# A graph network on one core: the eight largest groups counted in the second layer, and two kinds of load moved to ACT's queue

## What was changed

The groups are numbered anew. The first layer counts groups 8 to 199 instead of 0 to 191. Step k of the second layer counts group 7 - k first, in the place of its first group, and then eleven of the groups 200 to 287 instead of twelve of 192 to 287. So group 0 comes in the last step. Adding the sums of a step takes two additions instead of one. Beside that, ACT's queue now issues the passing of the table of entries (which tells the first tile and the number of visits of each group) and the 15 later loads of stored counts; SP's queue keeps the first such load. SP thereby no longer waits for the table's or the row sums' semaphores between its loads of indices and edge data. PE waits for the counts buffer later within a group, after it has read the group's entry.

```diff
--- before.py
+++ after.py
@@ -78,6 +78,7 @@
 assert all(v % 2 == 0 for v in VTS + (VT1,)) and NTILE < VISIT and VISIT * (NTILE + 1) < 2 ** 24
 
 
+OWN = CB - 1
 SLOTS = ((), (), (0, 1, 2), (3, 4, 5), (6, 7), (), (8, 9), (10, 11))
 assert sum(SLOTS, ()) == tuple(range(CB))
 
@@ -320,6 +321,7 @@
         sums_loaded = sem("sums_loaded")
         rows_done = sem("rows_done")
         rows_added = sem("rows_added")
+        rest_added = sem("rest_added")
         parts_first = sem("parts_first")
         left_made = sem("left_made")
         parts_second = sem("parts_second")
@@ -344,6 +346,15 @@
         def body_at(start, b):
             return nc.s_assert_within(start + b, 0, NBODY - 1,
                                       skip_runtime_bounds_check_because="b ends at NBODY - start")
+
+        def late_group(k, i):
+
+            return k * OWN + (NSTEP + NW0 + i - 1) if i else NSTEP - 1 - k
+
+        def load_sums(engine, at):
+
+            engine.dma_start(stored_sums.rearrange("p i a n -> p i (a n)"),
+                             counts_d[bass.ds(at, CB), :, :].rearrange("w p c -> p w c")).then_inc(sums_loaded, 16)
 
         def group(ap, g):
             return ap[:, bass.ds(g * GT, GT)]
@@ -424,12 +435,6 @@
 
             for u in range(RING):
                 load_pair(0, 0, u, True)
-            sp.wait_ge(win_made, NWG)
-            for h in range(NWG):
-                sp.dma_start(win_d[h * NH:(h + 1) * NH].rearrange("(p a) -> p a", a=1), win_i[0:NH, h:h + 1])\
-                  .then_inc(win_stored, 16)
-            sp.wait_ge(win_stored, 16 * NWG)
-            sp.dma_start(win_row[:, :], win_d.rearrange("(a n) -> a n", a=1)).then_inc(win_loaded, 16)
             with sp.Fori(1, NBODY) as b:
                 for u in range(RING):
                     load_pair(b, b, u, False)
@@ -443,14 +448,10 @@
 
             sp.dma_start(count_n[:, :], acc[0:1, 1, 0:N_PAD].rearrange("a (p t) -> a p t", t=NT)).then_inc(counts_moved, 16)
 
-            def load_sums(at):
-                sp.dma_start(stored_sums.rearrange("p i a n -> p i (a n)"),
-                             counts_d[bass.ds(at, CB), :, :].rearrange("w p c -> p w c")).then_inc(sums_loaded, 16)
-
             sp.wait_ge(counts_moved, 16)
             for i in (0, 1):
                 sp.wait_ge(c_stored[i], 16 + 16 * (NW0 // 2))
-            load_sums(0)
+            load_sums(sp, 0)
 
             t1 = table1.rearrange("(p t) d -> p t d", t=NT)
             for g in range(NG):
@@ -471,18 +472,10 @@
 
             for u in range(RING):
                 load_indices(0, u, None)
-            sp.wait_ge(rows_done, 1)
-            load_sums(CB)
             with sp.Fori(1, NSTEP) as k:
                 for t in range(2 * RING):
                     b = k * 2 + (t // RING - 1)
                     load_indices(b, t % RING, b)
-                    if t == 1:
-                        sp.wait_ge(rows_done, k * 3 - 1)
-                        load_sums(k * (2 * CB))
-                    if t == 5:
-                        sp.wait_ge(rows_done, k * 3 + 1)
-                        load_sums(k * (2 * CB) + CB)
             with sp.Fori(LBODY, bodies) as b:
                 for u in range(RING):
                     load_indices(b, u, b)
@@ -618,6 +611,15 @@
                 if since >= 2:
                     message(n - 4, u % 2)
 
+            def pass_entries():
+
+                act.wait_ge(win_made, NWG)
+                for h in range(NWG):
+                    act.dma_start(win_d[h * NH:(h + 1) * NH].rearrange("(p a) -> p a", a=1), win_i[0:NH, h:h + 1])\
+                       .then_inc(win_stored, 16)
+                act.wait_ge(win_stored, 16 * NWG)
+                act.dma_start(win_row[:, :], win_d.rearrange("(a n) -> a n", a=1)).then_inc(win_loaded, 16)
+
             def store_counts(b, u):
 
                 n = b * RING + (u - RING)
@@ -632,6 +634,8 @@
             def sweep(s, counted):
                 for u in range(RING):
                     pair_step(s * NBODY, u, u)
+                if counted:
+                    pass_entries()
                 with act.Fori(1, NBODY) as b:
                     for u in range(RING):
                         pair_step(s * NBODY + b, u, RING)
@@ -672,16 +676,30 @@
                 act.activation(parts[:, g % 2, :, 0, :], nodes[:, g * GT:(g + 1) * GT, :], ACT.Copy).then_inc(parts_first, 1)
 
 
-            def move_counts(k):
-                for i in range(CB):
+            def move_counts(k, which):
+                for i in which:
                     act.wait_ge(c_built, k * CB + (NW0 + i + 1))
                     act.activation(own_sums[:, i, :, :].rearrange("p a n -> p n a"),
                                    p_c[i % 2].rearrange("p (n a) -> p n a", a=TP)[:, :, 0:NT], ACT.Copy).then_inc(c_moved, 1)
 
-            move_counts(0)
-            with act.Fori(1, NSTEP) as k:
-                act.wait_ge(rows_done, k * 3)
-                move_counts(k)
+            def step(k, last):
+
+                act.wait_ge(rows_done, k * 3 + 1)
+                load_sums(act, k * (2 * CB) + CB)
+                move_counts(k, sum(SLOTS[:5], ()))
+                if not last:
+                    act.wait_ge(rows_done, k * 3 + 2)
+                    load_sums(act, k * (2 * CB) + 2 * CB)
+                move_counts(k, sum(SLOTS[5:], ()))
+
+            act.wait_ge(rows_done, 1)
+            load_sums(act, CB)
+            move_counts(0, range(CB))
+            act.wait_ge(rows_done, 2)
+            load_sums(act, 2 * CB)
+            with act.Fori(1, NSTEP - 1) as k:
+                step(k, False)
+            step(NSTEP - 1, True)
 
 
             for g in range(NG):
@@ -760,11 +778,12 @@
             seen = pe.alloc_register("seen")
             pe.reg_mov(seen, 0)
 
-            def count_edges(win, to, hots, keys, tiles, half):
+            def count_edges(win, moved, to, hots, keys, tiles, half):
 
                 entry = pe.value_load(win_row[0:1, bass.ds(win, 1)], min_val=0, max_val=VISIT * (NTILE + 1) - 1)
                 visits = nc.s_assert_within((entry // VISIT + (tiles - 1)) // tiles, 1, MAX_VISITS,
                                             skip_runtime_bounds_check_because="the entry's form")
+                pe.wait_ge(c_moved, moved)
                 pe.matmul(to[:, 0:2], zeros[:, 0:P], zeros[:, 0:2], start=True, stop=False, skip_group_check=True)
                 with pe.Fori(0, visits):
                     used = pe.snap(seen, min_val=0, max_val=NWIN * MAX_VISITS * 2)
@@ -779,8 +798,7 @@
 
             def count_early(b, u):
 
-                pe.wait_ge(c_moved, b * RING + (u - RING + 1))
-                count_edges(b + (u * LC - 1), p_c0, hot_src0, hot_key0, VTS[u], VH)
+                count_edges(b + (u * LC - 1 + NSTEP), b * RING + (u - RING + 1), p_c0, hot_src0, hot_key0, VTS[u], VH)
 
             def pair_step(b, u, since, window=None):
                 n = b * (2 * RING) + 2 * u
@@ -851,8 +869,7 @@
 
             def count_late(k, i):
 
-                pe.wait_ge(c_moved, k * CB + (NW0 + i))
-                count_edges(k * CB + (NW0 + i), p_c[i % 2], hot_src1, hot_key1, VT1, VH1)
+                count_edges(late_group(k, i), k * CB + (NW0 + i), p_c[i % 2], hot_src1, hot_key1, VT1, VH1)
 
             def row_sums(to, sums):
                 for a in range(NT):
@@ -1150,7 +1167,7 @@
                 blk = b * (2 * RING) + 2 * u
                 n = s * NB + blk
                 if counted:
-                    window_hots(window_entry(b + (u * LC - 1), VTS[u]), hot_src0, hot_key0, src_b0, key0, VTS[u], VH)
+                    window_hots(window_entry(b + (u * LC - 1 + NSTEP), VTS[u]), hot_src0, hot_key0, src_b0, key0, VTS[u], VH)
                 if since >= 2:
                     messages(n - 4, s, b if u >= 2 else b - 1, (u - 2) % RING)
                 if since >= 3:
@@ -1289,25 +1306,29 @@
                 dve.wait_ge(c_stored[i], 16 + 16 * (NW0 // 2))
             dve.sem_inc(rows_added, 1)
 
-            def add_rows(p_rows, done, at, blocks):
+            def add_stored(l, done, blocks):
 
                 dve.wait_ge(rows_done, done + 1)
                 dve.wait_ge(acc1_added, blocks)
-                to = acc[:, 0, bass.ds(at, CROW)]
-                dve.tensor_tensor(to, p_rows, to, ALU.add).then_inc(rows_added, 1)
-
-            def add_stored(l, done, blocks):
-                add_rows(p_stored, done, l * CROW, blocks)
+                to = acc[:, 0, bass.ds(l * CROW + NSTEP * CW, CROW)]
+                dve.tensor_tensor(to, p_stored, to, ALU.add).then_inc(rows_added, 1)
 
             def add_own(k, done, blocks):
-                add_rows(p_own, done, k * CROW + NLB * CROW, blocks)
+
+                dve.wait_ge(rows_done, done + 1)
+                dve.wait_ge(acc1_added, blocks)
+                rest = acc[:, 0, bass.ds(k * (OWN * CW) + (NSTEP + NW0) * CW, OWN * CW)]
```

(6 more changed lines are left out.)

## What the kernel has to compute

```python
dst = (6250 * uniform(200000) ** 2).astype(int32)     # then sorted; src is sorted along with it

# first layer, h = relu(layernorm(x)), a message for every edge
ef  = (relu(edge_attr @ We1 + be1) @ We2 + be2) * sigmoid(edge_weight @ Wt + bt)
msg = relu(concat([h[src], ef]) @ Wn1 + bn1) @ Wn2 + bn2
x   = x + h + segment_sum(msg, dst)

# second layer, h = relu(layernorm(x)), no work on an edge beside the sum
agg = segment_sum(h[src], dst)
x   = x + relu(relu((h + agg) @ W1 + b1) @ W2 + b2)
```

## Baseline

| what | value |
|---|---|
| time, median of 3 runs | 2948.9 us (2948.85 to 2953.81) |
| the profiled execution: its own time, its span | 2942.76 us, 2941.0 us |
| busy share of the span: PE, DVE, ACT, POOL | 83%, 67%, 34%, 70% |
| the chain that ended last: POOL, PE, "issue", DVE | 36%, 25%, 18%, 11% |
| POOL's indirect transfers (L533) | 2080, 2032.6 us busy, mean 977 ns |
| one-hot keys of the first layer (L1121, DVE, nodes) | 1280 tiles, 453.4 us busy |
| count products of the first layer (L774, PE, nodes) | 1280, mean 405 ns |
| count products of the second layer (L774, PE, arena) | 384, mean 525 ns |
| loads of stored counts (SP's queue) | 16, 2940 KB each |

### Profiler output for the unedited kernel

One profiled execution on the slowest core, in us unless ns is written; L12 is line 12 of the kernel. 1 busy time (PEld: TensorE's weight loads), 2 busy tenths in 40 slices (PEclk: granted clock), 3 DMA queues, 4 the chain that ended last, 5 costly groups with the idle time before them and its releaser, 6 DMA issues.

```text
span 2941.0 us, 56604 instructions
## 1 busy us (share of the span) xinstructions
PE 2437.6 (83%) x14584; PEld 1525.3 (52%) x14585; DVE 1961.3 (67%) x4114; ACT 996.6 (34%) x1000; POOL 2056.8 (70%) x2104
## 2 busy tenths in 40 slices
PE   4488999888988889988889988888846888877787
PEld 2244555555555555545555555555533666655564
DVE  6898887777777777777767776676575333344443
ACT  3133444444444444444444444444342111111111
POOL 3557777777777777777777777777706577777772
PEclk9799999999999999999999999999865787777788
DMA  5234454445544445544445545554424454455542
GB/s 201 77 106 145 153 153 150 150 151 156 156 151 150 150 151 155 156 153 151 150 151 156 160 151 151 159 157 151 114 71 140 135 161 146 134 161 160 161 119 76
DMA packets 229237, 424.69 MB, mean 144 GB/s; under 512 B 82703, under 2 KB 141584, under 8 KB 229072
## 3 DMA queue, kind: packets, MB, share of 16 engines
q1 hardware_dynamic: 126770, 222.59, 21.7%
q0 software_dynamic: 74752, 153.23, 20.9%
q10 hardware_dynamic: 27648, 48.18, 4.5%
HBM read 364.35 MB, written 59.43 MB: 144 GB/s over the span
## 4 chain that ended last, share of the span: by engine, by line
POOL 36%; PE 25%; issue 18%; DVE 11%; DVEq 5%; DMA 4%; SPq 1%; POOLq 1%; ACT 0%; ACTq 0%
POOL big L533 36%; PE ps L859 9%; PE ps L774 4%; PE ps L734 4%; DVE nodes L1121 2%; PE ps L743 2%; PE ps L754 2%; DMA big<-table,idx 2%; DVE arena L1121 2%; DVEq L1055 2%; PE ps L726 1%; PE ps L848 1%; DVE nodes L1118 1%; DVEq L1101 1%; DVEq L1121 1%
## 5 line engine op out<-in xcount | busy, mean ns | idle before, releaser
L533 POOL DMA_INDIRECT big<-table,idx x2080 | 2032.6, 977 | 762.5 <-issue 641.3
L612 ACT ACTIVATE big<-big 128x1024 f32<-128x1024 f32 x196 | 207.1, 1057 | 1030.1 <-DVE big L1070 1027.2
L774 PE MATMUL ps<-nodes 128*128 128x500 bf16 x1280 | 374.2, 405 | 192.6 <-DVE nodes L1121 191.3
L1070 DVE TENSOR_TENSOR big<-ps,big 128x1024 f32<-128x1024 f32 x196 | 239.6, 1223 | 342.4 <-DMA big<-table,idx 342.2
L1121 DVE TENSOR_SCALAR nodes<-iota_k,win_off,nodes 128x500 bf16<-128x500 f16 x1280 | 453.4, 406 | 0.0
L734 PE MATMUL ps<-arena,we 128*128 128x512 f32 x784 | 442.8, 692 | 9.1 <-DVE arena L1090 6.5
L754 PE MATMUL ps<-hot,big 128*128 128x64 f32 x3136 | 376.5, 274 | 8.3 <-DVE hot L1076 8.3
L754 PEld LDWEIGHTS ps<-hot,big 128*128 128x128 f32 x3136 | 369.0, 193 | 10.9 <-ACT big L612 8.5
L602 ACT ACTIVATE arena<-ps,cols 128x1024 f32<-128x1024 f32 x196 | 218.3, 1114 | 229.7 <-PE ps L726 143.4
L678 ACT ACTIVATE arena<-ps 128x490 f32<-128x490 f32 x96 | 100.1, 1043 | 560.2 <-PE ps L777 549.7
L774 PEld LDWEIGHTS ps<-nodes 128*128 128x128 bf16 x1280 | 93.4, 100 | 377.1 <-DVE nodes L1121 320.6
(11 more groups left out here) (141 smaller groups left out, 2367.0 us busy)
## 6 DMA issues: line engine op xcount, KB each, us to landing
arena<-in_ew SPq DMA_DIRECT2D x196, 512.0 KB
arena<-in_ea SPq DMA_DIRECT2D x196, 256.0 KB, 2.9
counts_d<-arena ACTq DMA_DIRECT2D x192, 245.0 KB
acc<-counts_d SPq DMA_DIRECT2D x16, 2940.0 KB
big<-table,idx POOLq DMA_INDIRECT x2080
table<-big SPq DMA_DIRECT2D x7, 672.0 KB, 3.0
idx<-in_src SPq DMA_DIRECT2D x260, 4.0 KB
xs<-in_x SPq DMA_DIRECT2D x7, 448.0 KB, 8.4
```

Source lines behind the costliest of these rows:

```text
L533: pool.indirect_dma_start(to(u, q, t), None, table, bass.IndirectOffsetOnAxis(ap=idx[:, u, at:at + 1], axis=0))\
L774: m = pe.matmul(to, hots[:, t, :], keys[:, t, :], start=False, stop=True, skip_group_check=True)
L1070: dve.tensor_tensor(msg[:, u % 2, :, :, :].rearrange("p q t d -> p (q t d)"), p_pre2, rows[:, u, :, :, :].rearrange("p q t d -> p (q t d)" ...
```

## On the chip

New time over old: 1.0148, so slower.

The change made the kernel slower: 2994.5 us (median of 7 runs, 2989.2 to 2998.8) against 2949.0 us (median of 8), a ratio of 1.0148 with a 95% interval of 1.0135 to 1.0160. The forecast was 2966 us, in a range of 2930 to 2994.

The account below looks back on a forecast made before the run. POOL was taken to pace the first layer's steady stretch, the chain of PE and DVE the second layer, nearly level with POOL's gathers. 104 - 50 - 37 = 17 us slower gave 2966 us, 2930 to 2994 in 8 cases of 10.

Parts of the forecast that it names:

- The first layer: First layer's hole at 140 to 220 us: waits for PE and for indices go away, a gain of 37 us.
- The price of the visits: Second layer: 41 more visits of four tiles, six DVE instructions and 2.5 us each, 104 us in all.
- What hides of them: Second layer: the ring of four pairs and the last body, which has no counting, absorb an estimated 50 us.
- Moving the loads: Loads moved off SP's queue: put at little, since the chain was not on them.
- nearly level: Second layer: a step's chain on PE and DVE takes 82.5 us, POOL's 64 gathers 80 us, both limits close.
- The other side, that the ring hides all but the last step: Second layer: only group 0's 15 extra visits cost, half taken up by the last body; about 2930 us; faster by over 0.2%: 0.25.

Follow-up runs that it names:

- the two kernels that have equal second layers: The changed kernel with one second-layer visit for each of the eight largest groups, 2903.5 us; the changed kernel with the old group numbering, 2943.7 us.

## Looking back

### Why the prediction got the direction right and the size wrong

**The main cause.** The eight largest groups need 48 visits of four tiles in the second layer where eight smaller groups needed 8, and each of the 40 extra visits lengthened the kernel by 2.39 us, 95.7 us in all. That is shown by the kernel with one visit for each of these groups, which took 2903.5 us and whose second layer was 708.2 us in place of 803.9 us, and by the one with every such visit made twice, which took 3111.5 us, 114.1 us more in the second layer for 48 more visits. With the groups moved and the loads left on SP's queue the kernel took 2997.2 us; with the loads moved and the groups left, 2943.7 us.

**The first layer: right.** The forecast was a gain of 37 us from the hole at 140 to 180 us, where POOL had issued 12 gathers in 40 us while DVE made the tiles of group 0. It now issues 30. The medians put the gain at 38 us (45.5 us slower in all, the second layer 83.6 us longer), and 40 us separate the two kernels that have equal second layers. The two profiles alone show 27.6 us, since the profiled execution of before was a quick one. The 10.9 us wait for indices behind the table's pass was counted as part of the gain, and moving that pass brought nothing by itself: with the loads alone the wait was gone, but POOL's longest wait for PE in the same stretch was 31.9 us, and the first layer was no shorter. With the groups alone a wait of 11.7 us for indices was still there, and the first layer of the profiled execution was nearly as short as with both (2197.7 against 2193.1 us).

**The price of the visits: right.** 41 extra visits at 2.5 us were forecast, 104 us; it is 40 at 2.39 us, 95.7 us. That the price came so close is in part luck: it was worked out as six DVE instructions one after the other, but DVE works only 2.0 us of a visit of 2.43 us and waits the rest for PE, which here runs at the lower of its two clocks.

**What hides of them: wrong.** This is the step that failed: 50 us were to be absorbed by the ring of four pairs and by the last body, in which PE was seen to wait for gathers. No row gave that size. In the profile before PE waits 31.3 us for gathers in the whole second layer; 18.0 us of that lie at its start, in every kernel measured here, and in the last body there is a single wait of 3.44 us. That leaves 13.3 us that could absorb anything, and it was made by the loads on SP's in-order queue, with a hole of 25.7 us in POOL's gathers. Moving the loads, which the prediction had put at little, took these waits away and shortened the second layer by 11.7 us with the groups left as before. After that nothing hides: the straight line from 8 to 48 to 96 visits leaves no part of the first 40 hidden. With the loads left on SP's queue the 40 visits lengthened the second layer by 85.6 us, 10 us less than the 95.7 us, so about 10 us is what the slack could hide, not 50. The two uses of it do not add up: once the groups are moved, moving the loads is worth only 2.0 us in the second layer.

The sum with the measured terms is 95.7 - 11.7 - 40 = 44 us, where the 40 us of the first layer come from the two kernels with equal second layers, against 45.5 us measured; with the term of 50 us it was 17 us.

The profile before had the answer. A step took 82.0 us on the chain of PE and DVE, where 64 gathers take 80 us, so the gathers were not what the chain waited for; a ring lets the gatherer run ahead, but it can't make a chain shorter that is already the longer of the two. The prediction read both numbers, called them nearly level, and then still booked the ring as slack.

**The other side, that the ring hides all but the last step.** It did not come about: the steps with groups 3 and 2 pay 9.4 and 9.5 us for four extra visits just as the last one pays 35.8 us for fifteen.

**Shares of busy time.** DVE is busy 34.67 us in the 82 us of a step before, 42%, PE 67.18 us and POOL 62.50 us. None is full, and yet DVE's new work is paid in full, as PE and DVE hand the tiles over and back: within a visit of 2.43 us PE waits 0.44 us for DVE and DVE 0.39 us for PE. Making half of PE's products in these visits gave 14 us back, half of DVE's key tiles 20 us. The Trainium skill's page "Perfetto Trace Analysis" ("Identifying the Most-Contended Engine") would optimize first the engine with the highest occupancy, and it judges TensorE not by the busy share of its matmuls but by its arithmetic rate and the busy share of its weight loads. The weight loads are busy 48.55 us of the 82 us, 59%, so by the shares read here POOL with 76% would come first, and the 42% of DVE would suggest room that the runs show isn't there.

**The queue.** The Trainium skill's page "DMA: Bandwidth & Descriptors" ("Issuing engines are not separate DMA queues") says that issuing transfers from several engines saves only the sequencer's time to initiate them. The 11.7 us here are more than that: SP took 0.38 us to issue one load, so 15 of them make some 6 us, an estimate from that one issue. On SP's queue the indices stood behind a load that waited for PE's sums, which left POOL without work for 25.7 us, and then behind the load's own 2940 KB, where 4 KB of indices took 13.01 us to land; on a queue of their own they did neither.

### What to carry to other kernels

Before moving work to an engine with idle time, measure the period of the stage along the chain of waits and compare it with the period of what feeds it; if the chain is the longer one, as here with 82.0 against 80 us, the buffer in between hides nothing, however idle the engine looks. Slack seen at the end of a stage may be the echo of a stall at its beginning: ask what makes it before booking it, and count it only once. And a cost that is paid per repetition is settled by two runs, one that takes it away and one that doubles it, since a straight line leaves no room for a hidden part.

### What the runs showed of the hardware that was not expected

A shorter part of DVE came with a faster PE. In the changed kernel the granted clock was 1.00, the level of 2.4 GHz, at 2842 to 2846 us, in the first visits of group 0, where PE was busy 2.27 of 4.00 us. From 2850 to 2880 us, where PE works 1.99 us of every 2.43 us, it was 0.50, the level of 1.2 GHz. When DVE made half of the key tiles, the same four products took 1.25 us, a visit 1.69 us, and the granted clock was 1.00 in these visits (2840 to 2856 us), with PE busy 11.21 of 16.00 us. With half of the products it was 0.50 (2840 to 2858 us), although PE was busy only 10.76 of 18.00 us; DVE was busy all of that time, and a visit took about 2.0 us. Each of these stretches was seen in one profiled execution, and why the clock fell in two of them and not in the third was not tested.
